# The squared ReLU of a channel mix: operands moved from SBUF to PSUM, and the positive part from VectorE to ACT

**Profile.** The page is one execution under the profiler, slowest core; times in us unless marked ns, Lnnn a source line. Parts: engine busy times, 40 slices in busy tenths (PEclk is TensorE's granted clock), DMA queues, the critical chain, the costliest instruction groups (busy, mean ns, idle before and its releaser), DMA issues.

```text
span 486.6 us, 5433 instructions; the slowest of 8 cores (481.0 to 486.6 us)
## 1 busy us (share of the span) xinstructions
PE 401.1 (82%) x1910; PEld 309.2 (64%) x1910; DVE 376.3 (77%) x521; ACT 256.9 (53%) x491; POOL 232.0 (48%) x191
## 2 busy tenths in 40 slices
PE   0689479698698598878599998898976779999996
PEld 0568258476598586757478886684765667864543
DVE  3769998999969999699567954667678895559673
ACT  2958719436376332753544426525318796446652
POOL 2061928356817545868136530477345863452110
PEclk9889859989789888979799998989999798999999
DMA  7842222500500353242315487552552522500001
GB/s 213 253 139 67 87 86 61 172 0 1 172 2 6 95 161 128 71 124 83 91 27 184 159 282 255 174 172 88 166 180 87 167 94 86 174 0 1 23 24 43
DMA packets 26731, 53.52 MB, mean 110 GB/s; under 512 B 1232, under 2 KB 1616, under 8 KB 26704
## 3 DMA queue, kind: packets, MB, share of 16 engines
q1 hardware_dynamic: 26704, 53.18, 35.1%
HBM read 52.12 MB, written 1.05 MB: 109 GB/s over the span
## 4 chain that ended last, share of the span: by engine, by line
DVE 37%; PE 24%; ACT 13%; issue 10%; DMA 9%; POOL 7%; SPq 0%; POOLq 0%; DVEq 0%; ACTq 0%
DVE tm_ab L1209 8%; DMA raw<-in_w_down 4%; PE ps L1785 4%; PE ps L1898 3%; DVE tm_mx L1158 3%; POOL tm_x_lo L603 2%; PE ps L1746 2%; DVE cm_k_lo L1335 2%; DMA raw<-in_w_gate 2%; PE ps L1886 2%; DVE tm_ekv L1201 2%; DVE tm_x_lo L1166 2%; ACT tm_hT L808 2%; PE ps L1766 2%; ACT tm_mx L815 2%
## 5 line engine op out<-in xcount | busy, mean ns | idle before, releaser
L630 POOL TENSOR_TENSOR w_lo<-raw,w_hi 128x2048 fp32r<-128x2048 f32 x15 | 71.7, 4792 | 78.1 <-ACT w_hi L779 78.1
L1610 PE MATMUL ps<-tm_x_hi,w_hi 128*128 128x512 f32 (+2 forms) x192 | 71.3, 384 | 26.1 <-DVE tm_ekv L1201 13.3
L1611 PE MATMUL ps<-tm_x_hi,w_lo 128*128 128x512 f32 (+2 forms) x192 | 69.3, 373 | 0.0
L1610 PEld LDWEIGHTS ps<-tm_x_hi,w_hi 128*128 128x128 f32 x192 | 41.2, 215 | 35.3 <-DVE tm_ekv L1201 14.7
L1615 PE MATMUL ps<-tm_x_lo,w_hi 128*128 128x512 f32 (+2 forms) x192 | 49.1, 370 | 6.3 <-DVE tm_x_lo L1166 4.3
L779 ACT ACTIVATE w_hi<-raw 128x2048 fp32r<-128x2048 f32 x17 | 32.7, 1929 | 25.0 <-DMA raw<-in_w_value 14.5
L1335 DVE TENSOR_TENSOR cm_k_lo<-cm_rl,cm_k_hi 128x512 fp32r<-128x512 f32 x16 | 31.7, 1986 | 17.7 <-ACT cm_k_hi L973 17.5
L1615 PEld LDWEIGHTS ps<-tm_x_lo,w_hi 128*128 128x128 f32 x192 | 35.3, 210 | 15.2 <-DVE tm_x_lo L1166 7.7
L1611 PEld LDWEIGHTS ps<-tm_x_hi,w_lo 128*128 128x128 f32 x192 | 41.6, 217 | 4.4
L603 POOL TENSOR_TENSOR tm_x_lo<-tm_mx,tm_x_hi 128x512 fp32r<-128x512 f32 (+2 forms) x24 | 35.1, 1493 | 16.4 <-ACT tm_x_hi L835 16.4
L1158 DVE SCALAR_TENSOR_TENSOR tm_mx<-tm_hT,rest,tm_mx 128x512 f32<-128x512 f32 (+2 forms) x48 | 33.9, 754 | 6.7 <-ACT tm_mx L815 6.7
(11 more groups left out here) (234 smaller groups left out, 1083.0 us busy)
## 6 DMA issues: line engine op xcount, KB each, us to landing
raw<-in_w_gate SPq DMA_DIRECT2D x8, 1024.0 KB, 6.4
raw<-in_w_up SPq DMA_DIRECT2D x8, 1024.0 KB, 5.3
raw<-in_w_down SPq DMA_DIRECT2D x8, 1024.0 KB, 5.9
raw<-in_w_key SPq DMA_DIRECT2D x5, 1024.0 KB, 7.0
raw<-in_w_value SPq DMA_DIRECT2D x5, 1024.0 KB, 7.1
tm_xi<-in_x SPq DMA_DIRECT2D x2, 1024.0 KB, 12.7
raw<-in_w_recept SPq DMA_DIRECT2D x2, 1024.0 KB, 6.7
raw<-in_w_q SPq DMA_DIRECT2D x2, 1024.0 KB, 5.6
```

The lines of the kernel that those rows point to most:

```text
L630: g.tensor_tensor(w_lo[n % RING][:, :, :], raw[i % RAW][:, :, :], w_hi[n % RING][:, :, :].bitcast(F32), ALU.subtract).then_inc(lo_done, 1)
L1610: mm(out[:, 0:N[c]], w_hi[i][:, k, cols], xh[k], start=k == 0, stop=False)
L1611: mm(out[:, 0:N[c]], w_lo[i][:, k, cols], xh[k], start=False, stop=False)
```

**Timings so far.**

| | before |
|---|---|
| time, median of 2 runs | 489.95 us (489.77 to 490.12) |
| profiled execution, its own time | 488.44 us |
| its span on the slowest core | 486.6 us |
| busy: TensorE, VectorE, ACT, GpSimd | 401.1, 376.3, 256.9, 232.0 us |
| granted TensorE clock, mean over the span | 0.923 |
| 222 to 241 us: TensorE busy, clock | 11.83 of 19 us, 0.84 |
| 256 to 289 us: TensorE busy, clock | 33.00 of 33 us, 1.00 |
| 289 to 311 us: TensorE busy, clock, DMA | 19.86 of 22 us, 0.92, 241 GB/s |
| cm_k_hi waited for by VectorE, 205 to 335 us | 17.5 us, 6 times |
| w_value transfers waited for by ACT, same stretch | 14.5 us, 3 times |

**Reference program.**

```python
h = rmsnorm(x, ln2_w)
sh = shift(h)
xk = h * time_mix_k2 + sh * (1 - time_mix_k2)
xr = h * time_mix_r2 + sh * (1 - time_mix_r2)
k2 = jnp.square(jax.nn.relu(xk @ W_key2))        # 512 -> 2048
r2 = jax.nn.sigmoid(xr @ W_recept2)
return x + r2 * (k2 @ W_value2)                  # 2048 -> 512
```

**Change tried.** ACT takes the positive part of a key tile from PSUM to SBUF. VectorE forms max(k, 0) times this positive part, in place in PSUM. ACT reads the high part from PSUM, and VectorE reads PSUM and the high part for the low part. The bank is free only then, so TensorE's waits go by the low parts (`klo_done`). Tiles 0 to 3 take turns in banks 4 and 3, later ones in 4, 3 and 5; bank 5 is that of the receptance product before. ACT takes the high half of VAL0 after positive part 1, and no longer ahead of the key tiles.

```diff
--- before.py
+++ after.py
@@ -414,7 +414,7 @@
     pOut = [bank(i) for i in (7, 0, 1, 2, 3)]
     cm_halo = bank(4)
     cm_pT = [bank(i) for i in (5, 0, 1, 7)]
-    cm_pK = [bank(4), bank(3)]
+    cm_pK = [bank((4, 3)[m % 2] if m < KT else (4, 3, 5)[(m - KT) % 3]) for m in range(IT)]
     cm_pR = [bank(5), bank(7)]
     cm_acc = [bank(i) for i in (0, 1, 2, 7)]
     ctx_banks = [[bank(6), bank(2)], [bank(5), bank(6)]]
@@ -962,6 +962,12 @@
                     for hi, _, src in context_blocks(part, b, ctx_banks[part][b], kb_hi, kb_lo, vb_hi, vb_lo):
                         s.activation(hi, src, ACT.Copy).then_inc(kv_hi_done, 1)
 
+            def cm_relu(m):
+
+                act.wait_ge(key_done, m + 1)
+                wait(act, sq_done, m - 1)
+                s.activation(rl[:, m % 2, :], cm_pK[m], ACT.Relu).then_inc(relu_done, 1)
+
             def cm_k_high(m):
                 act.wait_ge(sq_done, m + 1)
                 if m == KT:
@@ -970,14 +976,16 @@
                 if m >= 2 * KT and m % KT == 0:
 
                     act.wait_ge(*panel_used[VAL[m // KT - 2]])
-                s.activation(k_hi[m // KT % 2][:, m % KT, :], rl[:, m % 2, :], ACT.Copy).then_inc(khi_done, 1)
+                s.activation(k_hi[m // KT % 2][:, m % KT, :], cm_pK[m], ACT.Copy).then_inc(khi_done, 1)
 
 
             for n in range(KT, 2 * KT):
                 cm_high(n)
             weight_high(KEY1)
-            weight_high(VAL0)
             for m in range(IT):
+                cm_relu(m)
+                if m == 1:
+                    weight_high(VAL0)
                 cm_k_high(m)
                 for kind, n in AFTER_KEY[m - KT] if m >= KT else ():
                     weight_high(n) if kind == "w" else magnitudes(n)
@@ -1318,29 +1326,24 @@
                     for hi, lo, src in context_blocks(part, b, ctx_banks[part][b], kb_hi, kb_lo, vb_hi, vb_lo):
                         v.tensor_tensor(lo, src, hi.bitcast(F32), ALU.subtract).then_inc(kv_done, 1)
 
-            def cm_relu(m):
-
-                dve.wait_ge(key_done, m + 1)
-                if m >= 2:
-
-                    dve.wait_ge(klo_done, m - 1)
-                r = rl[:, m % 2, :]
-                v.tensor_scalar(r, cm_pK[m % 2], 0.0, None, ALU.max).then_inc(relu_done, 1)
+            def cm_square(m):
+
                 dve.wait_ge(relu_done, m + 1)
-                v.tensor_tensor(r, r, r, ALU.mult).then_inc(sq_done, 1)
+                v.scalar_tensor_tensor(out=cm_pK[m], in0=cm_pK[m], scalar=0.0, in1=rl[:, m % 2, :],
+                                       op0=ALU.max, op1=ALU.mult).then_inc(sq_done, 1)
 
             def cm_k_low(m):
                 dve.wait_ge(khi_done, m + 1)
                 i = m // KT % 2
-                v.tensor_tensor(k_lo[i][:, m % KT, :], rl[:, m % 2, :], k_hi[i][:, m % KT, :].bitcast(F32),
+                v.tensor_tensor(k_lo[i][:, m % KT, :], cm_pK[m], k_hi[i][:, m % KT, :].bitcast(F32),
                                 ALU.subtract).then_inc(klo_done, 1)
 
-            cm_relu(0)
             cm_low(2 * KT - 2)
             cm_low(2 * KT - 1)
+            cm_square(0)
             for m in range(IT):
                 if m:
-                    cm_relu(m)
+                    cm_square(m)
                 if m % KT:
                     cm_k_low(m - 1)
                 if m % KT == KT - 1:
@@ -1737,17 +1740,22 @@
                     if m == 0:
                         pe.wait_ge(cm_shift_done, 1)
 
-                    wait(pe, relu_done, m - 1)
+                    if m < KT + 2:
+                        wait(pe, klo_done, m - 1)
+                    elif m == KT + 2:
+                        pe.wait_ge(gate_done, 3)
+                    else:
+                        pe.wait_ge(klo_done, m - 2)
                     cols = slice(mm_ * P, (mm_ + 1) * P)
                     for k in range(KT):
                         if m == 0:
                             pe.wait_ge(cm_xhi_done, k + 1)
                         for w in (wh, wl):
-                            mm(cm_pK[m % 2], w[:, k, cols], cmx_hi[:, k, :], start=k == 0 and w is wh, stop=False)
+                            mm(cm_pK[m], w[:, k, cols], cmx_hi[:, k, :], start=k == 0 and w is wh, stop=False)
                     for k in range(KT):
                         if m == 0:
                             pe.wait_ge(cm_xlo_done, k + 1)
-                        ins = mm(cm_pK[m % 2], wh[:, k, cols], cmx_lo[:, k, :], start=False, stop=k == KT - 1)
+                        ins = mm(cm_pK[m], wh[:, k, cols], cmx_lo[:, k, :], start=False, stop=k == KT - 1)
                     ins.then_inc(key_done, 1)
 
             def cm_receptance():
@@ -1821,7 +1829,7 @@
                     pe.wait_ge(mean_done, 1)
                 context(1, b)
 
-            pe.wait_ge(relu_done, IT)
+            pe.wait_ge(klo_done, IT)
             pe.wait_ge(x1_done, 2)
             for a, b in LN_GROUPS:
                 xa_transposes(a, b)
```

**Outcome.** The kernel now needs 1.2% more time.

| | before | after |
|---|---|---|
| time, median | 489.49 us (486.94 to 492.95, 10 runs) | 495.41 us (493.33 to 497.10, 11 runs) |
| ratio, 95% interval | | 1.0121 (1.009 to 1.0152) |
| profiled execution, slowest span | 488.44 us, 486.6 us | 494.43 us, 492.6 us |
| busy: TensorE, VectorE, ACT, GpSimd | 401.1, 376.3, 256.9, 232.0 us | 403.6, 332.5, 265.6, 229.2 us |

The kernel is 1.2% slower, 5.9 us by the medians, although VectorE is busy 43.8 us less. Ratios leave out executions in which one die ran at a visibly lower clock; the medians and ranges given here do not, so the ratios decide.

A forecast was written before the change was run, and what follows sets the result against it. The prediction took VectorE to bound the path in the first stretch, with TensorE mostly full later. Its terms, -1.5 + 3 + 1 - 1.5, gave about +1 us: 491 us, range 484 to 497.

The forecast's parts named there:

- The first term of the sum (-1.5 us): First stretch of the channel mix: of 8.2 us saved, about 1.5 us remain, as tiles 2 and 3 run in series.
- the prices of tiles 11 and 15: Later key tiles: positive parts queue on ACT behind DMA waits; tile 11 about 3 us late, tile 15 1 or 2.
- the time given back: End of the key tiles: low parts freed from waiting beside GpSimd give back about 1.5 us.
- The change takes 8.2 us off VectorE in the first stretch: Square and low part, 4.55 and 5.08 us from SBUF, take 0.70 us each with one operand in PSUM.
- its rival, at 501 us: Serial key tiles idle TensorE, its clock drops, ACT's transfer waits hold it: 501 us; slower by over 2% given 0.07.
- The sum of about +1 us: Whole kernel: -1.5 + 3 + 1 - 1.5, about +1 us, no change worth the name; within 2% given 0.89.
- The one to faster: ACT keeps ahead and all 8.2 us reach the end: 482 us; faster by over 2% given 0.04.

**Why the prediction was right, and where its terms were mis-sized.**

The main cause of the slowdown: the positive part was given to ACT, which works in order and has waits for weight transfers between the key tiles. ACT's wait, and the weight copy or magnitude behind it, hold the positive part, this the square, and VectorE has the low part of the tile before queued behind the square; only that low part frees the PSUM bank in which TensorE wants to go on. With the positive part back on VectorE, and everything else of the change kept, the kernel ran at 0.9934 (0.9906 to 0.9963) of the time before, instead of 1.0121 (1.009 to 1.0152): 9.2 us. With it on ACT, but ahead of the transfer waits and the weight copies or magnitudes within each panel of four tiles, the ratio was 0.999 (0.9943 to 1.0036), 6.4 us less than after: the greater part of the cost is the place in ACT's order, not the time of the positive parts themselves. And with it on ACT behind the same waits, but with VectorE taking the low part ahead of the square, the ratio was 0.9961 (0.9933 to 0.9989), 7.8 us less. Each of these gives back more than the 5.9 us lost, since the PSUM operands gain time once the wait is out of the way. The move to ACT is dear without the rest of the change too: with square and low part left in SBUF, and the bank freed by the positive part as before, the ratio was 1.0191 (1.015 to 1.0232, 4 runs), though there eight of 16 squares were held beside GpSimd as well.

The prediction said no change within 2%, about 1 us slower, at 491 us of 484 to 497. Measured were 495.41 us, 5.9 us slower. The range and the mechanism held. The first term of the sum (-1.5 us) came out with the other sign, the prices of tiles 11 and 15 and the time given back were all too small, and these errors partly cancelled: the costs were underrated by 8.0 us and the time given back by 3.7. Had that come back as forecast, 1.5 us, the kernel would have taken about 499 us (an estimate, 495.4 + 3.7), outside the range; so it was in part luck that the number stayed inside.

- *The change takes 8.2 us off VectorE in the first stretch.* Right: before, square and low part took 4.55 and 5.08 us beside GpSimd, and after, no square took over 700 ns and no low part over 693 ns.
- *Of the 8.2 us about 1.5 remain, since tiles 2 and 3 run in series at 4.7 us each.* The serial order was there, its price mis-sized. The distance from tile 2 to tile 3 was 6.90 us (226.24 to 233.14), because after 8.21 us of idleness TensorE's 12 matmuls took 4.90 us instead of 2.7. That idleness was a wait for low part 0, behind the first of ACT's two weight copies (220.63 to 222.52); the second, which the prediction also put ahead of tiles 2 and 3, held neither on the slowest core. The granted clock was 0.69 between 222 and 241 us, where before had 0.84. Instead of 1.5 us gained by the start of keys 4 to 7, 1.4 us were lost (245.2 to 246.6 us). The prediction had this clock effect only in its rival, at 501 us; a part of it belonged in the sum. With the low part put ahead of the square, and the positive part still on ACT, the receptance product started at 230.6 us and not 235.7.
- *Tile 11 starts about 3 us late, tile 15 by 1 or 2.* The mechanism was right, to the tile: tile 11 waited 2.71 us on the slowest core, behind a `w_up` transfer, the magnitude, positive part 9, square 9 and low part 8. The waits were sized well for tile 11 and low for tile 15: in the mean of the cores TensorE waited 3.5 us in keys 8 to 11, where it had not waited before, and 3.7 us in keys 12 to 15, where it had waited 1.5. What the sum left out was the slow restart behind each wait. On the slowest core 8 matmuls took 3.42 us instead of 1.81 after tile 11's wait, and after 3.52 us of idleness tile 15 took 5.3 us instead of 2.7. So keys 8 to 11 grew by 5.2 us (3.5 of waiting, 1.7 of slower matmuls) and keys 12 to 15 by 3.6 us (2.2 of them waiting), 8.8 in place of 4.
- *Freed low parts at the end give back 1.5 us.* More came back: 5.2 us, 3.6 in the values of panel 2 with the wait behind them and 1.6 in those of panel 3, and the reason was the forecast one. Before, the low part of tile 15 took 4.60 to 4.70 us beside GpSimd on every core, the sums that TensorE needs next stood behind it, and TensorE waited 3.0 us for them in the mean of the cores; after, no low part took over 693 ns and TensorE did not wait there. A later TensorE is not needed for that: with the positive part on VectorE and the low part ahead of the square it came 4.0 us earlier than before, and did not wait either.
- *The sum of about +1 us.* From the stages: 1.4 us by the start of keys 4 to 7, 0.3 in keys 4 to 7, 5.2, 3.6, and 5.2 given back, together 5.3 us at the end of the mix (330.3 to 335.6 us). Nearly all of it reached the end: the rest took 153.5 us before and 153.0 after, and the mean span of the cores grew by 4.8 us.

The two strong rivals of the prediction each had a share. The one to slower, falling clock and TensorE held by transfers, is what happened, but at 6 us and not 10. The one to faster, 8.2 us reaching the end, did not happen, but most of it was in reach in another order: the in-place square in PSUM, with the positive part on VectorE and the low part ahead of it, ran at 0.9868 (0.9826 to 0.991), 6.5 us below before. The Trainium skill, Perfetto Trace Analysis, section "Optimizing Scalar/DVE Operations", says that work may be moved to the scalar engine where VectorE is saturated. By busy time this one looked it (77% before), but in the channel mix a part of that was time held up beside GpSimd (4.55 us for a square that otherwise took 0.69), which the PSUM operands removed; the move then put a wait on TensorE's path.

What stays open: how the cost divides between ACT's waits for transfers and the copies and magnitudes that follow them, as the positive part was moved ahead of both at once. At tile 11 on the slowest core ACT waited 0.60 us for the transfer and spent 1.91 us on the magnitude. No run gave the key tiles more banks either, so what the longer hold on a bank costs by itself was not measured.

**What to carry to other kernels.**

Before a step of a chain is moved to an emptier engine, read what stands ahead of it in that engine's order. A step on which the freeing of a buffer hangs should not stand behind waits for transfers, however idle the engine looks; here it cost 6.4 us, which came back when the same step went ahead of them on the same engine. Where an engine has both, put the operation that frees a buffer ahead of the one that waits for new work: here this one exchange of two calls gave 7.8 us. And where an operation is slow because of a neighbour, change its operands first and see whether it still needs to be moved.

**What the runs showed of the hardware.**

- With two SBUF inputs and the positive part on ACT, VectorE's square took 4.2 to 4.7 us in eight of 16 cases, each time when it began within one of GpSimd's low halves of 4.6 us; otherwise it took 0.69 us. With one operand in PSUM all 16 took 699 to 700 ns beside the same work. The order on ACT decides which operation is hit: with the positive part right behind the weight copy it was 8 squares and no low part, in the kernel before 3 squares and 5 low parts (slowest core of each).
- A gap of some microseconds is not paid in its own length alone. At tile 11 on the slowest core 2.71 us of idleness were followed by 8 matmuls in 3.42 us, 1.6 us more than at full clock, and the mean granted clock between 271 and 289 us was 0.91 instead of 1.00. After 3.52 us of idleness at tile 15 the 12 matmuls took 5.3 us instead of 2.7. After only 0.46 us at tile 13 they took 2.9.
